# Conditional residual chain: another division of the head among VectorE, ScalarE and GpSimd

### What does this kernel compute?

```python
# 0: dense layer and routed LoRA, top 2 of 8 experts
logits = x @ Wr.T + 5.0 * one_hot(lang)           # 8 experts
gates = softmax over the two largest logits        # zeros elsewhere
x = x + x @ W.T + 2.0 * sum_e gates[e] * (x @ A[e].T) @ B[e].T
# 1: codebook-quantized weight, groups of 128 columns
delta = lora_B @ lora_A * 0.5                      # 512 x 512, rank 64
cb = codebook / max(abs(codebook))
scale = exp(scale_log)
normalized = (weight + delta).reshape(512, 4, 128) / scale
quantized = cb[searchsorted((cb[:-1] + cb[1:]) / 2, normalized)]
w = (quantized - normalized) + normalized
x = x + x @ (w * scale + delta).T
# 2: x = x + down(silu(gate(x)) * up(x)), F = 1376, each with a LoRA
# 3: x = x + a rank-16 adapter of each batch entry
```

### Which lines change?

Delta comes of one float32 product for each row block, without a split of its factors. The identity is added by GpSimd to the diagonal blocks of w0 and of delta, so that both layers' products contain `y` itself, and the sixteen additions of results to `y` before the MLP fall away: the high and low halves are taken straight from PSUM. `y` is put together again later, by GpSimd, for six slices. The closing of the quantization is reduced to `w1q * scale + c_n[0] * scale`, on ScalarE in four pieces of 128 columns for each row block, and the addition of delta on VectorE; the terms minus and plus `normalized` are left out. ScalarE also normalizes row blocks 2 and 3. GpSimd does nothing else in the head. w1 is loaded in halves with a semaphore each, the first of them ahead of x; four small loads are issued by ScalarE. Order of work on TensorE, ScalarE and VectorE is as below.

```diff
+            def load_w1(half_):
+                sp.dma_start(w1[:, 2 * half_:2 * half_ + 2], w1v[:, 2 * half_:2 * half_ + 2]).then_inc(ld_w1[half_], 16)
+
             def load_x(h):
                 for c in range(0, KC, 2):
                     sp.dma_start(y[:, c:c + 2, half(h)], xv[:, c:c + 2, half(h)]).then_inc(ld_x[h], 16)
 
             sp.dma_start(lora1[:], t["lora1"].rearrange("r (u n) -> r u n", u=2)).then_inc(ld_l1, 16)
-            sp.dma_start(cbk[:], t["cb"].partition_broadcast(P)).then_inc(ld_cb, 16)
-            sp.dma_start(slog[:].rearrange("p (c g) -> p c g", g=KC), chunks(t["slog"])).then_inc(ld_slog, 16)
+            load_w1(0)
             sp.dma_start(aw[:], chunks(t["aw"])).then_inc(ld_aw, 16)
-            sp.dma_start(lang_i[:], t["lang"].partition_broadcast(P)).then_inc(ld_lang, 16)
-            sp.dma_start(consts[:, 0:masks], t["consts"][:, 0:masks]).then_inc(ld_c, 16)
             load_x(0)
             for c in range(0, KC, 2):
                 sp.dma_start(w0[:, c:c + 2], w0v[:, c:c + 2]).then_inc(ld_w0, 16)
-            for c in range(0, KC, 2):
-                sp.dma_start(w1[:, c:c + 2], w1v[:, c:c + 2]).then_inc(ld_w1, 16)
+            load_w1(1)
             load_x(1)
             sp.dma_start(b0[:], t["b0"]).then_inc(ld_b0, 16)
             sp.dma_start(idx[:, 0:NB], t["idx2"]).then_inc(ld_idx, 16)
...
             keep_warm(7, 11)
-            pe.wait_ge(a_l1, 1)
-            pe.wait_ge(v_l1, 1)
+            pe.wait_ge(ld_l1, 16)
             for o in range(KC):
...
-                three(ps[:, o], lora1_hi[:, 0, o * P:(o + 1) * P], lora1_lo[:, 0, o * P:(o + 1) * P],
-                      lora1_hi[:, 1], lora1_lo[:, 1], True, True).then_inc(s_delta, 1)
+                nc.tensor.matmul(ps[:, o], lora1[:, 0, o * P:(o + 1) * P], lora1[:, 1],
+                                 start=True, stop=True).then_inc(s_delta, 1)
...
             def l0_base(h, o):
                 for c in range(KC):
                     if h == 0 and o == 0:
+                        pe.wait_ge(a_yh, c + 1)
+                        pe.wait_ge(v_yl, c + 1)
                         pe.wait_ge(a_w0, c + 1)
                         pe.wait_ge(v_w0, c + 1)
                     three(ps[:, 4 * h + o], w0_hi[:, c, o * P:(o + 1) * P], w0_lo[:, c, o * P:(o + 1) * P],
...
-            y_ready(0)
-            pe.wait_ge(a_dc, 2)
-            pe.wait_ge(v_dc, 2)
-            l0_base(0, 0)
-            router(1)
-            for o in range(1, KC):
+                          gh_hi[:, half(h)], gh_lo[:, half(h)], False, True).then_inc(s_l0[h], 1)
+
+            for o in range(KC):
+                pe.wait_ge(a_dc, o + 1)
                 l0_base(0, o)
+                if o == 0:
+                    router(1)
...
             def w1_transpose(o):
-                pe.wait_ge(v_y, o + 1)
-                pe.wait_ge(*w1_by[o])
+                pe.wait_ge(a_yh, KC * 2 + o + 1)
+                pe.wait_ge(v_yl, KC * 2 + o + 1)
+                pe.wait_ge(v_w, o + 1)
...
             y_ready(2)
             l1(0, 0)
             l1(0, 1)
+            y_ready(3)
+            l1(1, 0)
             w1_transpose(2)
+            l1(1, 1)
             w1_transpose(3)
             l1(0, 2)
             l1(0, 3)
-            y_ready(3)
-            l1(1, 0)
+            l1(1, 2)
             t_up(0)
-            l1(1, 1)
-            l1(1, 2)
             l1(1, 3)
...
-            def result_hi(layer, h):
-
-                if layer < 2:
-                    act_e.wait_ge((s_l0, s_l1)[layer], KC * (h + 1))
+            def result_hi(done, h):
+
+                act_e.wait_ge(done[h], KC)
                 for c in range(KC):
-                    act_e.wait_ge(v_y, KC * (2 * layer + h) + c + 1)
-                    split_y(h, c)
-
-            def quant_add(events):
-
-                for k, o in events:
-                    if k == 6 and o >= 2:
-                        act_e.wait_ge(p_step, o - 1)
-                    else:
-                        act_e.wait_ge(v_step, products.index((k, o)) + 1)
+                    cast(y_hi[:, c, half(h)], ps[:, 4 * h + c]).then_inc(a_yh, 1)
+
+            def quant_add(k, *pair):
+
+                for o in pair:
+                    act_e.wait_ge(v_step, quant_order.index((k, o)) + 1)
                     nc.scalar.activation(w1q[:, o], w1q[:, o], ACT.Identity, bias=step[:, k - 1:k]).then_inc(a_step, 1)
 
-            act_e.wait_ge(ld_l1, 16)
-            cast(lora1_hi[:], lora1[:]).then_inc(a_l1, 1)
+            def group(o, g):
+                return slice(KC * o + g, KC * o + g + 1)
+
+            def normal(o):
+
+                act_e.wait_ge(v_rs, 1)
+                act_e.wait_ge(v_w1n, o + 1)
+                for g in range(KC):
+                    cols = w1n[:, o, g * P:(g + 1) * P]
+                    last = nc.scalar.activation(cols, cols, ACT.Copy, scale=rscale[:, group(o, g)])
+                last.then_inc(a_n, 1)
+
+            def scaled(o):
+
+                act_e.wait_ge(v_low, 1)
+                act_e.wait_ge(v_q, o + 1)
+                for g in range(KC):
+                    cols = w1q[:, o, g * P:(g + 1) * P]
+                    last = nc.scalar.activation(cols, cols, ACT.Identity, scale=scale[:, group(o, g)],
+                                                bias=low[:, group(o, g)])
+                last.then_inc(a_q, 1)
+
+            def w0_split(c):
+                act_e.wait_ge(p_w0, c + 1)
+                cast(w0_hi[:, c], w0[:, c]).then_inc(a_w0, 1)
+
+            def w1t_split(o):
+                act_e.wait_ge(s_w1t, o + 1)
+                cast(w1t_hi[:, o].rearrange("p c n -> p (c n)"), ps[:, o]).then_inc(a_w1t, 1)
+
+            act_e.dma_start(cbk[:], t["cb"].partition_broadcast(P)).then_inc(ld_cb, 16)
+            act_e.dma_start(slog[:].rearrange("p (c g) -> p c g", g=KC),
+                            t["slog"].rearrange("(c p) n -> p c n", p=P)).then_inc(ld_slog, 16)
+            act_e.dma_start(consts[:, 0:masks], t["consts"][:, 0:masks]).then_inc(ld_c, 16)
+            act_e.dma_start(lang_i[:], t["lang"].partition_broadcast(P)).then_inc(ld_lang, 16)
             act_e.wait_ge(ld_slog, 16)
             nc.scalar.activation(scale[:], slog[:], ACT.Exp).then_inc(a_es, 1)
-            for o in range(2):
+            for o in range(KC):
                 act_e.wait_ge(s_delta, o + 1)
                 nc.scalar.activation(delta[:, o], ps[:, o], ACT.Copy, scale=0.5).then_inc(a_dc, 1)
             act_e.wait_ge(ld_x[0], 32)
             for c in range(KC):
                 split_y(0, c)
-            act_e.wait_ge(ld_w0, 32)
-            for c in range(KC):
-                cast(w0_hi[:, c], w0[:, c]).then_inc(a_w0, 1)
-            quant_add(quant_order[0:4])
+            quant_add(6, 0, 1)
+            w0_split(0)
+            w0_split(1)
+            quant_add(5, 0, 1)
+            w0_split(2)
+            w0_split(3)
+            quant_add(4, 0, 1)
+            normal(2)
+            normal(3)
             act_e.wait_ge(ld_x[1], 32)
             split_y(1, 0)
             split_y(1, 1)
             split_y(1, 2)
             split_y(1, 3)
-            quant_add(quant_order[4:6])
+            quant_add(3, 0, 1)
             act_e.wait_ge(ld_b0, 16)
             cast(b0_hi[:], b0[:]).then_inc(a_b0, 1)
             act_e.wait_ge(v_dm, 1)
             nc.scalar.activation(rs1[:, 3], rs1[:, 2], ACT.Exp).then_inc(a_exp, 1)
-            quant_add(quant_order[6:10])
+            quant_add(2, 0, 1)
             for h in range(2):
                 act_e.wait_ge(s_ght, h + 1)
                 cast(gh_hi[:, half(h)], ps[:, 4 + h]).then_inc(a_gh, 1)
-                quant_add(quant_order[10 + 2 * h:12 + 2 * h])
-            result_hi(0, 0)
-            quant_add(quant_order[14:20])
-
-            def w1t_split(o):
-                act_e.wait_ge(s_w1t, o + 1)
-                cast(w1t_hi[:, o].rearrange("p c n -> p (c n)"), ps[:, o]).then_inc(a_w1t, 1)
-
+            quant_add(1, 0, 1)
+            scaled(0)
+            scaled(1)
+            result_hi(s_l0, 0)
+            quant_add(6, 2, 3)
+            quant_add(5, 2, 3)
             w1t_split(0)
-            quant_add(quant_order[20:22])
             w1t_split(1)
-            quant_add(quant_order[22:])
+            quant_add(4, 2, 3)
+            result_hi(s_l0, 1)
+            quant_add(3, 2, 3)
+            quant_add(2, 2, 3)
+            quant_add(1, 2, 3)
+            scaled(2)
+            scaled(3)
             w1t_split(2)
-            result_hi(0, 1)
             w1t_split(3)
...
             nc.vector.memset(idle[:], 0.0).then_inc(v_idle, 1)
-            dve.wait_ge(a_l1, 1)
-            lo_of(lora1_lo[:], lora1[:], lora1_hi[:]).then_inc(v_l1, 1)
...
+            TS(low[:], scale[:], c_n[:, 0:1], None, ALU.mult).then_inc(v_low, 1)
...
+            def whole_weight(o):
+
+                dve.wait_ge(a_dc, o + 1)
+                dve.wait_ge(ld_w1[o // 2], 16)
```

(266 more changed lines are left out.)

3 lines of the change are left out of this document (removed).

### What does the profiler show before the change?

How to read it: one execution, slowest core, us unless ns; L and a number is a source line. 1 busy time by engine, 2 the same in 40 slices (tenths; PEclk the granted TensorE clock), 3 DMA queues, 4 the chain that set the end, 5 groups by cost and what they waited for, 6 DMA issues and landing times.

```text
span 316.7 us, 4772 instructions
## 1 busy us (share of the span) xinstructions
PE 294.4 (93%) x1419; PEld 242.1 (76%) x1419; DVE 194.6 (61%) x284; ACT 122.1 (39%) x193; POOL 120.6 (38%) x172
## 2 busy tenths in 40 slices
PE   7889199668999999999999999999999999999994
PEld 3777188556888888888888888888878888888893
DVE  3999999996697645455333456585528444552253
ACT  3616265606335622443432344443226223432132
POOL 0097749557991099522112221001064661210000
PEclk9999789987999999999999999999999999999999
DMA  5954242210025455432334333222374533320003
GB/s 138 391 221 156 72 104 72 76 44 31 1 52 169 129 181 184 131 112 80 128 107 152 98 116 109 81 73 71 95 210 157 189 122 97 106 77 0 0 35 132
DMA packets 22966, 35.64 MB, mean 113 GB/s; under 512 B 4069, under 2 KB 12389, under 8 KB 22949
## 3 DMA queue, kind: packets, MB, share of 16 engines
q1 hardware_dynamic: 22804, 35.18, 34.8%
q10 hardware_dynamic: 144, 0.26, 0.2%
HBM read 32.29 MB, written 2.10 MB: 109 GB/s over the span
## 4 chain that ended last, share of the span: by engine, by line
PE 75%; DVE 17%; DMA 3%; SPq 2%; ACT 1%; issue 1%; DVEq 0%
PE ps L377 21%; PE ps L378 21%; PE ps L379 21%; DVE w1q L958 7%; PE ps L517 3%; DMA w<-w_dram 3%; PE ps L576 2%; PE ps L546 2%; PE ps L548 2%; PE ps L490 1%; DVE w1q L965 1%; ACT w1q L701 1%; DVE w1q L955 1%; DVE y L1006 1%; DVE rt L922 1%; PE ps L567 1%
## 5 line engine op out<-in xcount | busy, mean ns | idle before, releaser
L377 PE MATMUL ps<-y_hi,wgu_hi 128*128 128x512 f32 x176 | 69.5, 395 | 0.0
L378 PE MATMUL ps<-y_lo,wgu_hi 128*128 128x512 f32 x176 | 69.4, 394 | 0.0
L379 PE MATMUL ps<-y_hi,wgu_lo 128*128 128x512 f32 x176 | 69.4, 394 | 0.0
L1259 POOL CAST ad<-adr 128x64 fp32r<-128x64 f32 (+1 forms) x22 | 9.1, 416 | 129.7 <-PE ps L379 129.5
L1063 DVE TENSOR_TENSOR act<-silu_g,ps 128x512 f32<-128x512 f32 x22 | 15.1, 686 | 57.9 <-PE ps L517 57.9
L379 PEld LDWEIGHTS ps<-y_hi,wgu_lo 128*128 128x128 f32 x176 | 32.9, 187 | 8.1
L681 ACT ACTIVATE act_hi<-act 128x512 fp32r<-128x512 f32 x22 | 13.9, 632 | 64.3 <-DVE act L1063 64.3
L377 PEld LDWEIGHTS ps<-y_hi,wgu_hi 128*128 128x128 f32 x176 | 33.0, 187 | 7.1 <-issue 0.3
L378 PEld LDWEIGHTS ps<-y_lo,wgu_hi 128*128 128x128 f32 x176 | 33.0, 187 | 6.8
L377 PE MATMUL ps<-act_hi,wd_hi 128*128 128x512 f32 x88 | 34.5, 392 | 0.0
L378 PE MATMUL ps<-act_lo,wd_hi 128*128 128x512 f32 x88 | 34.5, 392 | 0.0
(11 more groups left out here) (167 smaller groups left out, 570.9 us busy)
## 6 DMA issues: line engine op xcount, KB each, us to landing
wgu<-wgu_dram SPq DMA_DIRECT2D x22, 512.0 KB, 3.3
blr<-bgu_dram SPq DMA_DIRECT2D x88, 64.0 KB
wd<-wd_dram SPq DMA_DIRECT2D x22, 256.0 KB, 3.9
y<-x_dram SPq DMA_DIRECT2D x4, 512.0 KB, 7.8
w<-w_dram SPq DMA_DIRECT2D x4, 512.0 KB, 8.1
out_dram<-y SPq DMA_DIRECT2D x7, 256.0 KB, 3.1
bdr<-bd_dram SPq DMA_DIRECT2D x8, 128.0 KB
a3r<-a_dram SPq DMA_DIRECT2D x8, 128.0 KB
```

What stands on the lines that cost most here:

```text
L377: nc.tensor.matmul(out, w_hi, r_hi, start=start, stop=False, skip_group_check=True)
L378: nc.tensor.matmul(out, w_hi, r_lo, start=False, stop=False, skip_group_check=True)
L379: return nc.tensor.matmul(out, w_lo, r_hi, start=False, stop=stop, skip_group_check=True)
L1259: copy(ad[:, s, :, 0], ad_raw(j, h))
```

### How fast was the old version?

| what | value |
|---|---|
| time, median of 3 runs | 321.17 us (319.58 to 322.57) |
| span of the profiled execution | 316.7 us |
| PE busy | 294.4 us (93%) |
| DVE busy | 194.6 us (61%) |
| ACT busy | 122.1 us (39%) |
| POOL busy | 120.6 us (38%) |
| mean over 0 to 90 us, in each 5 us | PE 4.01, DVE 4.34, ACT 2.26, POOL 3.11 |

### Faster or slower?

New time over old: 0.962, so faster.

The changed kernel took 308.57 us (median of 4 runs, 308.48 to 308.75), the kernel before 320.38 us beside it (319.51 to 322.57): a ratio of 0.962, 95% interval 0.958 to 0.966. The medians are 11.8 us apart, the spans of the two profiled executions 10.2 us (316.7 and 306.5).

What follows compares the result with a forecast made beforehand. TensorE's waits behind VectorE's GpSimd-slowed list were taken as the bound. Waits of 13.5 us shrink to about 6, the clock gives back 2, the late start takes 2: 7.5 us less, 313.5 us predicted, range 308.5 to 319.

Steps and rivals of the forecast that it cites:

- VectorE's list, slowed by GpSimd: Behind TensorE's waits in the first 94 us: VectorE's serial list, eight products taking 12.37 us where eight medians are 6.0.
- VectorE's own load: VectorE's work stays about equal: 3.0 and 9.9 us taken off, about 14 us of new operations added.
- The closing: End of the quantization: four closing steps of 0.752 us leave VectorE, 3.0 us in all.
- the sizing of the sum: First 94 us: 13.5 us of waits to about 6, clock gives back 2, late start takes 2: 7.5 us less.
- The term most out of size: TensorE's waits for gated values (7.6 us), low halves of transposed w1 (3.5) and w1q (2.4): 13.5 shrink to about 6.
- The late-start term: w1's first half ahead of x, last low half of w0 after six products: TensorE 2 to 3 us behind, counted as 2.
- The clock term: TensorE's granted clock, falling with idling to a mean of 0.56 between 35 and 40 us, gives back 2 us.
- The gated values: In the router's part, they should come near 35 instead of 38.5 us, with less clock lost.
- The rival: ScalarE's small scalings and later low halves of w0 make TensorE wait: about 325 us; chance 0.05 slower by over 1%.

### Why the direction was right and the size too small

The main cause of the gain is that GpSimd, through most of the head (the work ahead of the MLP), no longer reads SBUF while VectorE works on operations with two inputs there. With 29 sums added on GpSimd that nobody waits for, the changed kernel took 322.3 us in place of 308.6, a little more than the 320.7 us of the kernel before. With the same stretches filled by memory fills, which read nothing, it took 311.9 us, and its head ended 0.6 us later than without them. The kernel before, with GpSimd's part of the head cut to a few columns, took 301.3 us; that is a best case, since GpSimd's own steps became shorter too. The shorter list counts as well, at second place: with the full closing of the quantization put on VectorE the changed kernel took 313.5 us. These differences don't add up, since the parts share the same waits.

- That VectorE's list, slowed by GpSimd, stood behind TensorE's waits was right. The expert selection fell from 7.7 to 3.3 us, and in the trace with the idle sums a 64-column step of it took 1.08 us in place of 0.23.
- The trace agrees with the Trainium skill here: its page "SBUF — State Buffer", section "SBUF: two separate sides", has VectorE and GpSimd share one port pair as an exclusive lock, taken for a whole instruction, by VectorE's operations with two SBUF inputs only against a GpSimd operation that reads SBUF. Sums with delta took 1.45 us under GpSimd's sums and 0.69 under its fills.
- That VectorE's own load would stay about equal was nearly right for the work: VectorE was busy 78.1 us of the first 90 before and 64.6 after, and of the 13.5 us between them 6.3 are the stretch of eight quantization products (12.37 us before, 6.04 with GpSimd quiet) and 4.4 that of the selection. With the sixteen additions to y put back the kernel took 310.2 us, 1.6 more; that edit also took GpSimd's additions to the diagonals away, and TensorE was through the matmuls that wait for the low halves of w0 1.7 us earlier, so the price of the additions alone stays open. The closing was sized at 3.0 us of VectorE's time. With it in full on VectorE the kernel took 313.5 us, 4.9 more: 2.5 of them are a longer wait of TensorE at the end of the second pair's chain, and behind it the clock was at 0.83 from 65 to 75 us, where it is 1.00 in the changed kernel.
- The step that failed is the sizing of the sum: waits of 13.5 us (for the gated values, which are the experts' low-rank results times their gates, for the low halves of the transposed w1, and w1q) down to 6, the clock giving back 2, a late start taking 2, 7.5 us in all. The term most out of size is the first: the three named waits fell to 1.8 us, not 6.
- The late-start term was too small: 3.8 us more (waits for the low halves of w0, 0.2 to 4.0), not 2; part of it is GpSimd once more, whose additions to the diagonals stretched two low halves of w0 from 1.28 to 1.80 us. The two terms are not independent: with the old order of loads and splits the wait for w0 was 1.0 us and 4.1 us of the wait for the gated values came back, so the late start hides that much of it.
- Unforeseen were 2.6 us for the transfers of the ranks to the first gate and up operations, and 0.5 us for low halves of y. The kernel before has no such wait for ranks: there 13.0 us pass between TensorE's first matmul for them and their first use, and in the changed order of work it reaches that use after 7.7 us. With the small waits, all that TensorE waited in the head fell from 17.9 to 11.4 us, 6.5 us.
- The clock term was mis-sized: about 4.6 us by the estimate that follows, not 2. The first rank matmul of the MLP's second half began at 99.61 us before and 89.97 after, 9.64 us earlier. Of these 6.5 are waits; on the other side the matmuls that warm TensorE up took 4.88 us against 4.36, and delta in one float32 product for each row block 3.89 against 2.98. That leaves some 4.6 us for the clock. Before, it was at 0.56 to 0.87 in six stretches of 5 us between 35 and 80 us; after, at 1.00 in all of the first 90. The gated values came at 33.5 us; about 35 was forecast.
- The measured 308.57 us lies 0.07 us inside the range from 308.5 to 319, at its very end, and that is luck more than sizing. The gain is 11.8 us by the medians where 7.7 was forecast from 321.17.
- The rival, new waits for ScalarE's small scalings and for the low halves of w0 and 325 us, failed by its time. Its wait for w0 came, 4.0 us, but while the gated values were far from ready, and so it took the place of part of their wait of 7.6 us. At the second pair, where the scalings stand, TensorE waited 1.8 us, less than the 2.4 before.

### What carries over to other kernels?

Before giving a second engine part of a serial list, compare the durations of one instruction with and without that engine running: if the same shape takes 0.7 and 1.4 us, the help is paid for by the helped. Keep GpSimd's two-input operations away from those of VectorE with both inputs in SBUF, or lay them over VectorE's reads of PSUM, as the changed kernel does with the sums that put y together. A wait of TensorE can cost more than its length, since the clock may fall behind it; here neither the length of the waits nor the number of their pieces told when it would, so look at the granted clock of the stretch.

### What did the runs show of the hardware?

- Under GpSimd's sums, back to back, a VectorE sum of 128x512 with both inputs in SBUF took 1.45 us (0.69 alone), a 128x64 one 1.08 (0.23); a reduction of 128x64 (0.22) and splits that read PSUM (2.47 us for four) were unchanged.
- GpSimd's fills left those two-input sums alone, but a VectorE comparison with scalars on 128x512 took 0.83 us in the longest case there, where the longest in the changed kernel is 0.55. The Trainium skill, in its page "SBUF — State Buffer", section "SBUF: two separate sides", lets any GpSimd operation lock out a VectorE operation in a 2-port mode; that this one was in such a mode no run here shows.
- One t_lo split stood 3.80 us under four GpSimd sums that ran back to back for 5.07 us (0.91 us in the changed kernel): more than one of them passed ahead of it.
- Behind a wait of 4.1 us the clock was at 0.52 for 5 us, and behind one of 2.4 us, in the kernel before, at 0.50 from 64 to 66 us. Behind waits of 2.6 and 1.4 us for w0 in the changed kernel it stayed at 1.00; behind 2.6, 2.2 and 0.5 us at the same place, with the idle sums on GpSimd, it was at 0.80 from 25 to 30 us.
